# A two-layer graph network: the second edge pass run from the last chunk of edges to the first, with one node chunk a step from the seventh step on

## The edit

The second edge pass takes edge chunk 59 in step 0 and edge chunk 0 in step 59; the first edge pass stays as it was. Node chunk n of the plan is now rows 500(59 - n) to 500(60 - n). `released(n)` counts the edge chunks from the end that must be added before those rows are final, and the bound that the runtime flag verifies is now the largest target of a chunk, not the smallest. `NODE_FROM` allows node chunk c from step c + 5 on, and `released(0)` = 2 allows the first from step 6 on; by the new plan one stands at each of the steps 6 to 63, an extra one behind step 7, and one behind the last edge step.

```diff
+NODE_FROM = 5

-def released(c, chunks):
-    return min(chunks, 1 + math.ceil(math.sqrt(chunks * (c + 1))))
+def dst_bound(k, chunks):
+    return CHUNK * (k + 1) ** 2 / chunks
+
+def released(n, chunks):
+    c = chunks - 1 - n
+    left = [k for k in range(1, chunks + 1) if dst_bound(k, chunks) + P * blocks(k - 1) <= CHUNK * c]
+    return chunks - max(left, default=0)

 # plan_inside
-        while c < chunks and released(c, chunks) + DRAIN - 1 <= step:
+        while c <= step - NODE_FROM and released(c, chunks) + DRAIN - 1 <= step:

+    def node_rows(table, c):
+        at = (EC - 1 - c) * CHUNK
+        return table[at:at + CHUNK, :]

+        L0.update(chunk=lambda k: k, ...)
+        L1.update(chunk=lambda k: EC - 1 - k, ...)

 # map_load, expand, make_onehot
-                    B, v = blocks(k), k % L["map_slots"]
+                    B, v = blocks(L["chunk"](k)), k % L["map_slots"]
 # x1_load, out_store
-                sp.dma_start(fx[u], x1_dram[c * CHUNK:(c + 1) * CHUNK, :].rearrange("(j p) f -> p j f", p=ROWS)).then_inc(x1_loaded[u], 16)
+                sp.dma_start(fx[u], node_rows(x1_dram, c).rearrange("(j p) f -> p j f", p=ROWS)).then_inc(x1_loaded[u], 16)
 # gather1
-                direct_gather(x1_dram, rows1, k, k % ROW_SLOTS, L1["gathered"][k % ROW_SLOTS])
+                direct_gather(x1_dram, rows1, L1["chunk"](k), k % ROW_SLOTS, L1["gathered"][k % ROW_SLOTS])
 # sum_rows (pick_rows and add_sums likewise)
-                    at, _, pieces = bank_pieces(tile, SUM_BANK)
+                    at, _, pieces = bank_pieces(L1["chunk"](k) * TPC + t, SUM_BANK)
 # attend
-                bank = banks[place[c]]
+                bank, at = banks[place[c]], (EC - 1 - c) * CHUNK
```

More of the change, by code:

```diff
@@ L399, in gnn_two_layers @@
         L0, L1 = edge_sems(0, ROW_SLOTS0), edge_sems(1, ROW_SLOTS)
-        L0.update(rel_t=rel_t0, onehots=onehot0, windows=window0, table=x, xd=xdT0, map_slots=MAP_SLOTS0)
-        L1.update(logit=sem("logit"), weight=sem("weight"), rel_t=rel_t1, onehots=onehot1, windows=window1, table=x1_dram, xd=xdT1, map_slots=MAP_SLOTS1)
+        L0.update(chunk=lambda k: k, rel_t=rel_t0, onehots=onehot0, windows=window0, table=x, xd=xdT0, map_slots=MAP_SLOTS0)
+        L1.update(chunk=lambda k: EC - 1 - k, logit=sem("logit"), weight=sem("weight"), rel_t=rel_t1, onehots=onehot1, windows=window1, table=x1_dram, xd=xdT1, map_slots=MAP_SLOTS1)
         ends_marked, held_summed, held = sem("ends_marked"), sem("held_summed"), sem("held")
@@ L465, in step @@
                 def step(k, u, i):
+                    e = L["chunk"](k)
                     if k >= ESLOTS:
                         sp.wait_ge(L["onehot"], k - ESLOTS + 1)
-                    sp.dma_start(L["rel_t"][k % ESLOTS], rel_dram[k * CHUNK:(k + 1) * CHUNK].partition_broadcast(P)).then_inc(L["rel"][k % ESLOTS], 16)
-                    B, v = blocks(k), k % L["map_slots"]
+                    sp.dma_start(L["rel_t"][k % ESLOTS], rel_dram[e * CHUNK:(e + 1) * CHUNK].partition_broadcast(P)).then_inc(L["rel"][k % ESLOTS], 16)
+                    B, v = blocks(e), k % L["map_slots"]
                     _, firsts = nc.values_load_multi_w_load_instructions(
-                        first_row[0:1, k * TPC:(k + 1) * TPC], engines=(mybir.EngineType.SP,), min_val=0, max_val=N - WINDOW,
+                        first_row[0:1, e * TPC:(e + 1) * TPC], engines=(mybir.EngineType.SP,), min_val=0, max_val=N - WINDOW,
                         skip_runtime_bounds_check_because="VectorE bounds it")
@@ L534, in x1_load @@
                     sp.wait_ge(n2["xb"], c - NODE_SLOTS + 1)
-                sp.dma_start(fx[u], x1_dram[c * CHUNK:(c + 1) * CHUNK, :].rearrange("(j p) f -> p j f", p=ROWS)).then_inc(x1_loaded[u], 16)
+                sp.dma_start(fx[u], node_rows(x1_dram, c).rearrange("(j p) f -> p j f", p=ROWS)).then_inc(x1_loaded[u], 16)
             def out_store(c, u, i):
                 sp.wait_ge(n2["out"], c + 1)
-                sp.dma_start(out[c * CHUNK:(c + 1) * CHUNK, :].rearrange("(j p) f -> p j f", p=ROWS), fo[u]).then_inc(out_stored[u], 16)
+                sp.dma_start(node_rows(out, c).rearrange("(j p) f -> p j f", p=ROWS), fo[u]).then_inc(out_stored[u], 16)
             def l1_loads(narrow):
@@ L824, in attend @@
                     pe.wait_ge(n2["t"], before[c] + 1)
-                bank = banks[place[c]]
+                bank, at = banks[place[c]], (EC - 1 - c) * CHUNK
                 pe.matmul(bank[0:ROWS, 0:TPC * D], ident[0:ROWS, 0:ROWS], fx[u].rearrange("p j f -> p (j f)"), start=True, stop=False)
                 for j in range(TPC):
-                    mm = pe.matmul(bank[0:ROWS, j * D:(j + 1) * D], node_table[:, c * CHUNK + j * ROWS:c * CHUNK + (j + 1) * ROWS], center[:, :],
+                    mm = pe.matmul(bank[0:ROWS, j * D:(j + 1) * D], node_table[:, at + j * ROWS:at + (j + 1) * ROWS], center[:, :],
                                    start=False, stop=(j == TPC - 1))
@@ L1108, in _ @@
                                      op0=ALU.is_ge, op1=ALU.add).then_inc(room_ready, 1)
-            dve.tensor_scalar(room[:, 2:3], win_f[0:NPART, 0:1], 2.0, 0.0, ALU.subtract, ALU.max).then_inc(room_ready, 1)
+            dve.tensor_scalar(room[:, 2:3], win_f[0:NPART, 0:1], 2.0, 0.0, ALU.add, ALU.max).then_inc(room_ready, 1)
             dve.wait_ge(room_ready, 4)
@@ L1113, in _ @@
             dve.wait_ge(room_ready, 5)
-            dve.tensor_tensor(room[:, 3:4], dst_f[:, 0:1], room[:, 2:3], ALU.is_ge).then_inc(room_ready, 1)
+            dve.tensor_tensor(room[:, 3:4], dst_f[:, 0:1], room[:, 2:3], ALU.is_le).then_inc(room_ready, 1)
             dve.wait_ge(room_ready, 6)
@@ L1316, in pick_rows @@
                 dve.wait_ge(gate_step, 2 * k + 2)
-                B = blocks(k)
+                e = L1["chunk"](k)
+                B = blocks(e)
                 for t in range(TPC):
@@ L1321, in pick_rows @@
                         dve.wait_ge(summed, tile - PICKS + 1)
-                    dve.tensor_scalar(pick1[tile % PICKS][:, 0:B * P], iota_f[0:ROWS, 0:B * P], rel_col[0:ROWS, tile:tile + 1], gate1[0:ROWS, u, t:t + 1],
+                    dve.tensor_scalar(pick1[tile % PICKS][:, 0:B * P], iota_f[0:ROWS, 0:B * P], rel_col[0:ROWS, e * TPC + t:e * TPC + t + 1], gate1[0:ROWS, u, t:t + 1],
                                       ALU.is_equal, ALU.mult).then_inc(picked, 1)
             def add_sums(k, u, i):
+                e = L1["chunk"](k)
                 _, firsts = nc.values_load_multi_w_load_instructions(
-                    first_row[0:1, k * TPC:(k + 1) * TPC], engines=(mybir.EngineType.DVE,), min_val=0, max_val=N - WINDOW,
+                    first_row[0:1, e * TPC:(e + 1) * TPC], engines=(mybir.EngineType.DVE,), min_val=0, max_val=N - WINDOW,
                     skip_runtime_bounds_check_because="VectorE bounds it")
                 for t, first in enumerate(firsts):
-                    at, n, _ = bank_pieces(k * TPC + t, SUM_BANK)
+                    at, n, _ = bank_pieces(e * TPC + t, SUM_BANK)
                     if t == 0:
```

## The program it belongs to

```python
def L0(h, snorm, W, gamma, beta, src, dst):      # first layer
    z = h @ W.T
    e = z[src] * z[dst]
    ex = exp(e - segment_max(e, dst)[dst])
    alpha = ex / segment_sum(ex, dst)[dst]
    hout = segment_sum(alpha * z[src], dst) * snorm
    hout = (hout - mean(hout, 0)) * rsqrt(var(hout, 0) + 1e-5) * gamma + beta
    return elu(hout)

def L1(x, src, dst, W1, b1, W2, b2, gamma, beta):   # second layer
    h = relu(concat([x[src], x[dst]], 1) @ W1 + b1)
    w = sigmoid(h @ W2 + b2)[:, 0]
    agg = segment_sum(w[:, None] * x[src], dst)
    return layernorm(x + agg) * gamma + beta

x = layernorm(x + L0(x, ...))      # called x1 below
x = layernorm(x + L1(x, ...))
```

## The kernel as it stood

| | before |
|---|---|
| median of 3 runs | 1415.8 us (1413.76 to 1417.76) |
| the profiled execution | 1412.12 us |
| its span | 1410.3 us |
| PE busy | 1053.5 us (75%) |
| DVE busy | 1177.8 us (84%) |
| ACT busy | 921.7 us (65%) |
| POOL busy | 762.6 us (54%) |
| mean granted TensorE clock | 0.907 |

### Profiler output for the unedited kernel

How to read it: one execution, slowest core, us unless ns; L and a number is a source line. 1 busy time by engine, 2 the same in 40 slices (tenths; PEclk the granted TensorE clock), 3 DMA queues, 4 the chain that set the end, 5 groups by cost and what they waited for, 6 DMA issues and landing times.

```text
span 1410.3 us, 24683 instructions
## 1 busy us (share of the span) xinstructions
PE 1053.5 (75%) x6132; PEld 818.9 (58%) x6132; DVE 1177.8 (84%) x3382; ACT 921.7 (65%) x2395; POOL 762.6 (54%) x603
## 2 busy tenths in 40 slices
PE   3666677888888884006776738898999999999972
PEld 2444456666666663006666626666777877777751
DVE  3899999999999995997999935467998887888885
ACT  9777777788777874007888813344556666666676
POOL 5877777777777620001111157888887765655321
PEclk9899899999899998558999969999999999999986
DMA  4434344444454431773676744455656655666432
GB/s 100 107 99 97 91 116 123 121 122 127 127 138 144 141 94 43 221 212 84 173 183 169 182 117 113 112 139 149 161 138 176 172 165 167 169 169 166 138 91 85
DMA packets 265481, 191.93 MB, mean 136 GB/s; under 512 B 43744, under 2 KB 251739, under 8 KB 265339
## 3 DMA queue, kind: packets, MB, share of 16 engines
q1 hardware_dynamic: 226939, 159.08, 41.6%
q0 software_dynamic: 38400, 31.28, 9.1%
HBM read 158.85 MB, written 30.90 MB: 135 GB/s over the span
## 4 chain that ended last, share of the span: by engine, by line
DVE 22%; PE 14%; DMA 9%; issue 6%; POOL 5%; ACT 3%; SPq 2%; DVEq 1%; ACTq 0%; POOLq 0%
DMA arena<-rel_scratch 6%; POOL arena L595 5%; PE psum L818 3%; DVE arena L1288 3%; DVE arena L1254 3%; PE psum L685 3%; DVE arena L1282 2%; DVE node_table L1230 2%; DVE arena L1344 2%; DMA arena<-in_x 2%; DVE node_table L1335 2%; PE psum L826 2%; PE psum L828 2%; DVE arena L1322 2%; DMA arena<-x_scratch,idx_all 1%
## 5 line engine op out<-in xcount | busy, mean ns | idle before, releaser
L595 POOL DMA_INDIRECT arena<-in_x,idx_all x240 | 358.4, 1493 | 144.7 <-issue 74.9
L595 POOL DMA_INDIRECT arena<-x_scratch,idx_all x240 | 295.7, 1232 | 83.0 <-issue 82.1
L685 PE MATMUL psum<-arena 128*128 128x125 f32 x1776 | 221.3, 277 | 1.0 <-DMA arena<-x_scratch 0.9
L685 PEld LDWEIGHTS psum<-arena 128*128 128x128 f32 x1776 | 210.9, 194 | 1.4 <-issue 1.4
L743 PE MATMUL psum<-arena 125*128 125x128 f32 (+2 forms) x532 | 126.3, 387 | 110.3 <-ACT arena L879 110.3
L777 PE MATMUL psum<-ident,arena 128*120 128x128 f32 x500 | 102.0, 286 | 131.7 <-ACT arena L968 131.7
L631 POOL MEMSET node_table<- 128x600 f32 x50 | 29.9, 598 | 273.2 <-ACT arena L968 273.2
L743 PEld LDWEIGHTS psum<-arena 125*128 125x128 f32 x532 | 89.2, 206 | 132.3 <-ACT arena L879 121.6
L1039 ACT ACTIVATE arena<-arena 125x128 f32<-125x128 f32 x240 | 98.8, 482 | 94.2 <-DVE arena L1363 94.2
L777 PEld LDWEIGHTS psum<-ident,arena 128*120 128x120 f32 x500 | 74.4, 187 | 141.4 <-ACT arena L968 132.6
L1147 DVE TENSOR_SCALAR arena<-arena,win_f 128x500 f32<-128x500 f16 x222 | 108.6, 528 | 50.0 <-DMA arena<-rel_scratch 45.1
(11 more groups left out here) (130 smaller groups left out, 2582.3 us busy)
## 6 DMA issues: line engine op xcount, KB each, us to landing
arena<-rel_scratch SPq DMA_DIRECT2D x120, 125.0 KB, 3.6
arena<-in_node_vec SPq DMA_DIRECT2D x50, 300.0 KB, 3.4
arena<-in_x SPq DMA_DIRECT2D x50, 300.0 KB, 4.0
x_scratch<-arena SPq DMA_DIRECT2D x50, 300.0 KB, 3.2
arena<-x_scratch SPq DMA_DIRECT2D x60, 250.0 KB
out<-arena SPq DMA_DIRECT2D x60, 250.0 KB
arena<-in_x SPq DMA_DIRECT2D x100, 128.0 KB, 2.5
arena<-x_scratch SPq DMA_DIRECT2D x100, 128.0 KB
```

The source lines that it names most:

```text
L595: pool.indirect_dma_start(out=rows[u][0:ROWS, t, :], out_offset=None, in_=table, in_offset=bass.IndirectOffsetOnAxis(ap=idx_all[0:ROWS, k, ...
L685: mm = pe.matmul(banks[1][:, t * ROWS:(t + 1) * ROWS], L["windows"][v][:, (t * B + w) * D:(t * B + w + 1) * D], L["onehots"][v][:, at:at + ...
```

## Forecast, written ahead of the run

It took edge chunks to cost by their blocks and node chunks, with arithmetic unchanged: tail -23, three-block -19, two-block -1, one-block +22, filling +6, sum -15 us, so 1415.8 becomes 1401 us, range 1385 to 1413.

## Measured

The edit saved 2.9% of the run time.

| | before | changed |
|---|---|---|
| median | 1416.78 us (4 runs, 1413.76 to 1420.51) | 1374.96 us (4 runs, 1371.99 to 1379.63) |
| ratio | | 0.9707, 95% interval 0.9683 to 0.9732 |
| span of the profiled execution | 1410.3 us | 1370.2 us |
| busy PE / DVE / ACT / POOL | 1053.5 / 1177.8 / 921.7 / 762.6 us | 1034.4 / 1165.5 / 916.5 / 765.8 us |
| mean granted TensorE clock | 0.907 | 0.919 |

The kernel became 41.8 us faster; 15 were forecast. The first gather of the second edge pass starts at 824.07 us before and at 826.29 us now, so the whole gain lies in the second edge pass and the node stage inside it.

A forecast was written before the change was run, and what follows sets the result against it.

The forecast's parts named there:

- The end shrinks by 23 us: Behind the last sum: five node chunks fewer, at 4.7 us each, take 23 us off the 40 us tail.
- One-block chunks cost 7.5 us instead of 6.5: Second edge pass, last 22 chunks: GpSimd's gathers and node addition set 7.5 us each, 165 us against 143, 22 us more.
- Filling the pipeline costs 6 us: Start of the second edge pass: three-block work meets a cold TensorE and larger windows, an estimated 6 us more.
- Three-block chunks with one node chunk take 10.6 us: Second edge pass, 13 three-block chunks: eleven at 10.6 us, two without nodes at 8.5, 134 us against 153, 19 us less.
- Two-block chunks: about 1 us less: Second edge pass, the 25 two-block chunks, 226 us before: about 1 us less in all.
- The strongest way to the other side: Second edge pass: lockstep and late loads make one-block chunks 8.4 us, three-block stay 11.8; 1440 us; chance of slower 0.08.

## Looking back

### Why the prediction was right in its direction and too small by almost two thirds

In what follows a one-, two- or three-block chunk is an edge chunk whose targets lie in windows of one, two or three blocks of 128 rows, a doubled step is one that carries two node chunks, and a stretch is the time of VectorE's additions for the chunks of one kind.

The main cause of the 41.8 us: from the last edge chunk to the first, the rows of the node chunks become final early, at first faster than one node chunk a step, where in the old order many become final only near the end. A node chunk that is ready early can be held back by the cap (node chunk c not before step c + 5), one that is ready late cannot be drawn forward. So every step from the seventh on carries a node chunk, one step is doubled instead of twelve, and three instead of seven node chunks are still to be scaled and stored when the last addition ends. Neither half does it alone: the reversed order without the cap, with 14 doubled steps, took 1399.3 us (17 us gained), the old order with at most one node chunk a step 1426.6 us (10 us lost), both together 1375.0 us.

By stretches, the three-block chunks take 30.5 us less, the two-block ones 20, the end 19; the one-block chunks take 21.5 us more, and the first addition comes about 8 us later: 40 us, as the spans differ by 40.1.

What a node chunk costs depends on where it stands. Behind the last addition it is 4.7 us (moving seven of them there lengthened the end from 20.4 to 53.5 us). As the only one in a three-block step it is 1.7 us (10.0 against 8.3 us). As the second of a step it depends on the neighbours: 1.7 us in the changed kernel's single doubled step (11.7 against 10.0 us), 3.6 us on average in the old order (taking all twelve out shortened the two stretches by 43 us), and about 5 us where 14 doubled steps are crowded into the first half of the reversed order (63 us more for 13 of them). In a one-block step the numbers do not agree: (164.5 - 143) / 16 = 1.3 us against the kernel before, whose GpSimd was busy 117 of the 143 us; 6.5 against 5.1 us for single steps of the reversed order without the cap; and 35.5 / 12 = 3.0 us by the whole stretch of that run. A single price is not shown there.

The change takes eleven node chunks from second places and four from the end, and puts sixteen more into one-block steps (the sixteenth comes, on balance, from the three- and two-block steps with one). For the three- and two-block stretches that gives 11 x 3.6 + 1.7 = 41 of the 50.5 us; most of the rest is the 8 us of the two-block stretch below.

- *The end shrinks by 23 us, five node chunks of 4.7 us.* The price was right, the count one too high: by the count that gave seven before, three are left and not two, and the end fell by 4 x 4.7 = 19 us, from 39.4 (1370.9 to 1410.3) to 20.4 (1349.8 to 1370.2).
- *One-block chunks cost 7.5 us instead of 6.5, 22 us more in all.* Right in size: 164.5 us against 143. The reason given, GpSimd's gathers and addition at 7.6 us a step, is not shown: GpSimd waits for VectorE during 34 us of that stretch. A rival reason, that SyncE waits for the result it is to store and so issues the next load of the offsets late, fell when a store issued one position later left the time at 1376.4 against 1375.0 us. What sets these steps stays open.
- *Filling the pipeline costs 6 us.* The size came: the first addition is 8.5 us later, 2.2 us of it from before the pass. No row had given the 6 us, and the two reasons named, a TensorE at a low clock and larger windows, were not tested, so this is luck as much as judgement.
- *Three-block chunks with one node chunk take 10.6 us, at most 9.0 + 1.8; 19 us go.* This step failed. Such a step takes 10.0 us (from the transposes at 947.48 to those at 957.48), and the stretch fell by 30.5 us, from 153 to 122.5. The price of the third block, 1.8 us, was right (10.0 against 8.2 us); the 9.0 us that it was added to were not.
- *Two-block chunks: about 1 us less.* This failed most: 226 us became 206. The 1 us was given without a working. A two-block step with one node chunk takes 8.2 us in both kernels; the old trace already had it, where the transposes that open two such steps start at 1064.61 and 1072.85 us. The forecast took the mean of the stretch instead, 226 / 25 = 9.0 us.

Both failures have one source. The 9.0 us was a mean over a stretch that held three doubled steps (27 node chunks by the old plan, where the forecast counted 26) and steps in which TensorE already spread three-block chunks, since it runs three chunks ahead of the additions that bound the stretch. With 8.2 in its place the forecast's own sum gives 10.0 us for a three-block step, 127 us for that stretch and 205 us for the two-block one: 26 and 21 us go instead of 19 and 1, and the sum is -42 us instead of -15. That this is the measured number owes something to luck, since the end was counted 4 us too high and the three-block stretch still fell by 4 us more.

With the doubled steps alone taken out, in the old order, the two-block stretch is 214 us; the other 8 us, down to 206, go with the chunks that TensorE runs ahead into, one-block ones in the reversed order; this part was read from the plans and not tested.

With 9.0 us as the price of one node chunk a step, the eleven second node chunks looked nearly free, and the forecast credited their removal with (19 + 1) / 11 = 1.8 us each. That is TensorE's own work for a node chunk, and all that a doubled step costs when it stands alone; in the old order the mean is 3.6 us. The 43 us that went with twelve of them split into about 14 us in which TensorE stood idle (21 us in the two stretches before, 7 us without doubled steps), 12 x 1.8 = 22 us of its own work, and 8 us left over, in which the same matmuls ran slower (granted clock 0.98 and 0.97 before, 0.99 in both without doubled steps); the split is an estimate. The idle time is mostly not in the doubled steps' second node chunk: over the two stretches before, TensorE's sums waited 10.7 us for VectorE's additions, its gate matmuls (L807) 5.3 us for ScalarE, and the node chunks' own matmuls 0.9 us for VectorE's scaling. It falls on the steps beside them too: a two-block step behind a doubled one took 11.4 instead of 8.2 us, a three-block one 13.0 instead of 10.0.

The Trainium skill, page "Perfetto Trace Analysis", section "Optimization Strategy", says that where the most-contended engine changes over time, interleaving those regimes may help in addition to work inside each. The gain agrees with that: before, GpSimd was busy 117 of 143 us with the one-block chunks and 68 of 153 us with the three-block ones, now 110 of 165 and 84 of 121 us, and the kernel is 42 us faster. But the busiest engine did not change here: TensorE led in all three stretches, before (127 of 143, 218 of 226, 140 of 153 us) and after.

The strongest way to the other side, lockstep in every step (one-block chunks 8.4 us, three-block ones kept at 11.8, 1440 us), did not come: by their stretches they took 7.5 and 9.4 us.

### What to carry to other kernels

When steps are doubled unevenly in a pipelined plan, read the price of a plain step from the distance of two equal instructions on the engine that sets the pace (8.2 us here, and 10.0 with the third block's 1.8 us added, as the kernels without crowded steps confirmed), not from the mean of a stretch (9.0 and 11.8 us). Then price the moved work at each place where it may stand; here the same node chunk cost 4.7 us at the end, 1.7 us alone in a three-block step, and 1.7 to about 5 us as the second of a step, the more the closer such steps stand. And ask what an order makes possible: an order that makes work ready early leaves the plan free to spread it, and one that makes it ready late does not. The reversal alone gave 17 us, and 42 together with the cap.

### What was not expected of the hardware

Once the doubled steps were gone but one, TensorE's pace was strikingly regular: three-block steps of 10.0 us in a row, two-block steps of 8.2, the granted clock 1.00 from 858 to 1185 us. Before, it was 0.98 and 0.97 in the corresponding stretches, in which TensorE had idled 8 and 13 us. The same 532 sum matmuls took 121.8 us before and 112.1 us after, their waits not counted. Single steps show where such time goes: after TensorE had waited 1.20 us for ScalarE in the step from 1149.06 us, eight sum matmuls took 3.50 us instead of the 1.97 us of the step before, and the granted clock fell to 0.85 for that step from 1.00.
